# Attention's output and the state-space stage in one function: inverse sums spread by TensorE, constants loaded beside, carries copied by GpSimd

**Profiler page.** One profiled execution on the slowest core, in us unless ns is written; L12 is line 12 of the kernel. 1 busy time (PEld: TensorE's weight loads), 2 busy tenths in 40 slices (PEclk: granted clock), 3 DMA queues, 4 the chain that ended last, 5 costly groups with the idle time before them and its releaser, 6 DMA issues. The chain is left out here.

```text
span 3662.4 us, 70112 instructions
## 1 busy us (share of the span) xinstructions
PE 3278.9 (90%) x23937; PEld 1913.7 (52%) x23937; DVE 2919.9 (80%) x3000; ACT 2777.6 (76%) x4730; POOL 1540.9 (42%) x1253
## 2 busy tenths in 40 slices
PE   7699999999999999548999999999999999986798
PEld 4233333333333333234776676677766767765554
DVE  2689999999999999144999889998899889997122
ACT  2168888888888888415999888889988888986133
POOL 3100000000000000003888888888888888888000
PEclk9679999999999999868999999999999999999899
DMA  5420211202020200150111111111111111112322
GB/s 174 100 38 5 40 22 24 40 5 41 5 40 5 41 5 5 60 168 30 47 59 53 45 61 58 65 64 59 56 53 45 61 59 60 53 51 73 128 74 81
DMA packets 97543, 196.83 MB, mean 54 GB/s; under 512 B 18048, under 2 KB 33184, under 8 KB 95712
## 3 DMA queue, kind: packets, MB, share of 16 engines
q1 hardware_dynamic: 81616, 174.28, 17.3%
q10 hardware_dynamic: 14096, 14.29, 1.2%
q0 software_dynamic: 1536, 4.20, 0.6%
HBM read 140.82 MB, written 51.38 MB: 52 GB/s over the span
## 5 line engine op out<-in xcount | busy, mean ns | idle before, releaser
L988 POOL TENSOR_TENSOR m_g<-m_hs,m_cb 128x512 f32<-128x512 f32 x1024 | 1294.7, 1287 | 209.1 <-DVE m_hs L1286 197.2
L575 DVE TENSOR_REDUCE a_mx<-a_ps_m 128x2 f32<-128x1024 f32 x1024 | 1241.6, 1223 | 78.1 <-PE a_ps_m L433 58.7
L551 ACT ACTIVATE a_probs<-a_ps_s 128x512 f32<-128x512 f32 x2048 | 1110.7, 596 | 192.3 <-PE a_ps_s L463 138.6
L1286 DVE TENSOR_TENSOR_SCAN m_hs<-m_da,m_carry,m_ps_x 128x512 f32<-128x512 f32 x768 | 956.7, 1270 | 101.6 <-PE m_ps_x L1061 58.7
L433 PE MATMUL a_ps_m<-a_k,a_q 48*128 48x512 f32 x2048 | 765.3, 466 | 34.6 <-DMA a_q<-q_scr 20.1
L463 PE MATMUL a_ps_s<-a_q,a_k 50*128 50x512 f32 x2048 | 764.0, 454 | 13.6 <-DVE a_mx L575 5.8
L1061 PE MATMUL m_ps_x<-m_ident,m_bu 128*128 128x128 f32 x4096 | 638.2, 279 | 102.8 <-DVE m_hs L1286 91.0
L1204 ACT ACTIVATE m_da<-m_delta,m_a_cur 128x512 f32<-128x512 f32 x1024 | 720.5, 713 | 3.5 <-DVE m_hs L1286 3.4
L1061 PEld LDWEIGHTS m_ps_x<-m_ident,m_bu 128*128 128x128 f32 x4096 | 485.0, 143 | 440.0 <-issue 320.7
L470 PE MATMUL a_ps_o<-a_probs,a_v 128*32 128x256 f32 x8192 | 661.6, 395 | 11.8 <-ACT a_o L538 8.8
L1189 ACT ACTIVATE m_bu<-m_dut,m_bt 128x512 f32<-128x512 f32 x896 | 639.3, 714 | 25.5 <-PE m_ps_x L1061 25.3
(11 more groups left out here) (134 smaller groups left out, 2255.3 us busy)
## 6 DMA issues: line engine op xcount, KB each, us to landing
m_cb<-c_scr SPq DMA_DIRECT2D x128, 512.0 KB, 3.7
y_scr<-m_ysb SPq DMA_DIRECT2D x16, 1024.0 KB, 6.7
ffn_y<-y_scr SPq DMA_DIRECT2D x16, 1024.0 KB, 10.2
a_k<-k_scr SPq DMA_DIRECT2D x96, 128.0 KB, 6.6
a_q<-q_scr SPq DMA_DIRECT2D x96, 128.0 KB, 8.7
q_scr<-p_partsq SPq DMA_DIRECT2D x16, 512.0 KB, 3.3
k_scr<-p_partsk SPq DMA_DIRECT2D x16, 512.0 KB, 3.3
m_xn<-xn_scr SPq DMA_DIRECT2D x16, 512.0 KB, 5.0
```

The lines of the kernel that those rows point to most:

```text
L551: nc.scalar.activation(probs[:, t % PR, HEADS[j]], turned(i), ACT.Exp, scale=float(DK) ** -0.5).then_inc(exped, 1)
L575: nc.vector.reduce_max(mx[:, i:i + wide], ps_m[:, b:b + wide], AX.X).then_inc(m_maxed, 1)
L988: nc.gpsimd.tensor_tensor(g[:, t % NG], hs[:, t % NHS], cb[:, quarter % 2, n % CQ], ALU.mult).then_inc(g_ok, 1)
L1286: nc.vector.tensor_tensor_scan(hs[:, t % NHS, rev], da[:, t % NDA, rev], ps_x[:, t % NX, rev], carry[:, n, i:i + 1] if p else 0.0, ALU.mul ...
```

**Timings so far.**

| | before |
|---|---|
| time, median of 3 runs | 3686.49 us (3682.69 to 3690.24) |
| the profiled execution's own time | 3664.22 us |
| span of its trace | 3662.4 us |
| TensorE matmul busy | 3278.9 us (90%) |
| VectorE busy | 2919.9 us (80%) |
| ScalarE busy | 2777.6 us (76%) |
| GpSimd busy | 1540.9 us (42%) |

**Computes.**

```python
attn = softmax(Q @ K.T / sqrt(16)); o = attn @ V      # per head; the sums are divided out later
h  = o @ wo + bo                                      # attention's output
x  = layernorm(h)
xh, z = split(x @ in_w.T)                             # state-space block, once forward, once backward
xc = silu(conv_b + causal_conv(xh, 4 taps))
dt, Bm, Cm = split(xc @ xproj_w.T)
delta   = softplus(dt @ dt_w.T + dt_b)
deltaA  = exp(delta * -exp(A_log))                    # "decay", 512 channels x 16 states
deltaBu = delta * xc * Bm
for t:  h_t = deltaA_t * h_(t-1) + deltaBu_t ;  y_t = sum over states of h_t * Cm_t
y = (y + xc * D) * silu(z) ;  return y @ out_w.T
h = h + forward + backward
```

**Modification.**

`attention_out` and `mamba` become one function with two blocks of engine programs and a barrier between them; the first block's buffers are given back and the second block's large rings take their place. In the first block the inverse sums no longer go through memory: for each chunk two matmuls with a 0/1 matrix `spread` put them on the rows of their heads in PSUM, and VectorE multiplies from there. The first block's loops over chunks are unrolled, with one `ps_t` and one `ps_i` buffer. The state-space constants, the taps, `a_cur` and the first two `xn` chunks are loaded or made in the first block. In the second block the ring of decays has nine buffers where it had seven, the slots of several fills and copies are moved by one to three, the SiLU from slot 24 to 26, and the carry is copied by GpSimd after its product of each fourth tile.

```diff
-NDA, NHS, NG, NBU = 7, 8, 5, 3
+NDA, NHS, NG, NBU = 9, 8, 5, 3
...
-        PE_AT = {XH: (-13, -12), XH + 1: (-7, -6), XH + 2: (-5, -4), XH + 3: (-2, -1),
+        PE_AT = {XH: (-12, -11), XH + 1: (-6, -5), XH + 2: (-4, -3), XH + 3: (-2, -1),
...
-                 DELTA: (37,), DELTA + 1: (37,), DELTA + 2: (43,), DELTA + 3: (43,),
-                 Z + 3: (49, 50), DUT: (53,), DUT + 1: (54,), DUT + 2: (55,), DUT + 3: (56,)}
+                 DELTA: (37,), DELTA + 1: (37,), DELTA + 2: (44,), DELTA + 3: (44,),
+                 Z + 3: (50, 51), DUT: (54,), DUT + 1: (55,), DUT + 2: (56,), DUT + 3: (57,)}
...
-        ACT_AT = {XH: -7, XH + 1: -1, XH + 2: 1, XH + 3: 3, YT: 10, YT + 1: 15, YT + 2: 19, YT + 3: 23, SILU: 24,
-                  Z: 27, PROJ: 33, Z + 1: 35, BT: 36, Z + 2: 39, SOFTPLUS: 43, SOFTPLUS + 1: 49,
-                  Z + 3: 55, DUT: 58, DUT + 1: 59, DUT + 2: 60, DUT + 3: 61}
+        ACT_AT = {XH: -6, XH + 1: 0, XH + 2: 2, XH + 3: 4, YT: 13, YT + 1: 18, YT + 2: 22, YT + 3: 25, SILU: 26,
+                  Z: 28, PROJ: 33, Z + 1: 35, BT: 36, Z + 2: 39, SOFTPLUS: 44, SOFTPLUS + 1: 50,
+                  Z + 3: 56, DUT: 59, DUT + 1: 60, DUT + 2: 61, DUT + 3: 62}
...
-                  DELTA: 37, DELTA + 1: 38, JOIN: 41, JOIN + 1: 42,
-                  DELTA + 2: 43, DELTA + 3: 44, JOIN + 2: 47, JOIN + 3: 48}
-        DU_AT = {42: (0, 1), 48: (2, 3)}
+                  DELTA: 37, DELTA + 1: 38, JOIN: 42, JOIN + 1: 43,
+                  DELTA + 2: 44, DELTA + 3: 45, JOIN + 2: 48, JOIN + 3: 49}
+        DU_AT = {43: (0, 1), 49: (2, 3)}
...
+# first block, sync
+                for n in range(CHUNKS):
+                    b, c, buf = n // NC, n % NC, n % 2
+                    if n >= 2:
+                        sp.wait_ge(on_ok, ONE + n - 1)
+                    for m in range(KD):
+                        src = o_scr.rearrange("(b g) h r s -> b (g h) r s", b=B)[b, m * heads:(m + 1) * heads, :, c * CH:(c + 1) * CH]
+                        sp.dma_start(o_in[:, buf, m], src[:, 0:DK]).then_inc(in_ok[buf], 16)
+                    if n == 1:
+                        load_constants()
+                for s in range(2):
+                    sp.wait_ge(x_stored[s], ONE + 16)
+                    load_xn(s)
...
+# first block, tensor
+                def spread_inverse(n):
+                    b, c = n // NC, n % NC
+                    rows = slice(c * B * H, (c + 1) * B * H)
+                    heads = P // DK
+                    for m in range(KD):
+                        first = b * H + m * heads
+                        last = nc.tensor.matmul(ps_i[:, m], spread[rows, first:first + heads].rearrange("p h d -> p (h d)"), sums[rows, :],
+                                                start=True, stop=True)
+                    last.then_inc(inv_ps, 1)
...
+                spread_inverse(0)
+                for n in range(CHUNKS + 1):
+                    if n < CHUNKS:
+                        pe.wait_ge(on_ok, ONE + n + 1)
+                        if n + 1 < CHUNKS:
+                            spread_inverse(n + 1)
+                        project(n)
+                    if n:
+                        transposes(n - 1)
...
+# first block, vector
+                    nc.vector.tensor_tensor(o_n[:, n % 2], o_in[:, n % 2], ps_i[:, :, :], ALU.mult).then_inc(on_ok, 1)
...
+                nc.vector.reduce_max(pick[:, :], ident.rearrange("p (c n) -> p n c", n=B * H), AX.X).then_inc(pick_ok, 1)
+                dve.wait_ge(pick_ok, ONE + 1)
+                nc.vector.tensor_copy(spread[:, :, :], pick[:, :, None].to_broadcast([P, B * H, DK])).then_inc(spread_ok, 1)
+                dve.wait_ge(sums_in, ONE + 16 * NC)
+                nc.vector.reciprocal(sums[:, :], sums[:, :]).then_inc(inv_ok, 1)
+                dve.wait_ge(ow_in, ONE + 32)
+                for n in range(CHUNKS + 1):
+                    if n < CHUNKS:
+                        scale(n)
+                    if n:
+                        norm(n - 1)
+                    if n == 2:
+                        dve.wait_ge(w_in, 16 * 16)
+                        make_taps()
...
+# second block, gpsimd, after the product of tile t
+                    if i == ND - 1 and p < NC - 1:
+                        first = t % NHS - (ND - 1)
+                        nc.gpsimd.tensor_copy(carry[:, n, :], hs[:, first:first + ND, 0 if z else CH - 1]).then_inc(carry_ok, 1)
...
+# second block, vector
                     if t >= NHS:
                         dve.wait_ge(g_ok, t - NHS + 1)
+                        if i == 0 and where((t - NHS) // TILES)[2] < NC - 1:
+                            dve.wait_ge(carry_ok, carries(t - NHS))
                     if p and i == 0:
-                        dve.wait_ge(carry_ok, (s // NC * (NC - 1) + p - 1) * DS + n + 1)
+                        dve.wait_ge(carry_ok, carries(t - TILES))
...
-                    if i == ND - 1 and p < NC - 1:
-                        first = t % NHS - (ND - 1)
-                        dve.wait_ge(h_ok, t + 1)
-                        nc.vector.reduce_max(carry[:, n, :], hs[:, first:first + ND, end:end + 1], AX.X).then_inc(carry_ok, 1)
```

More of the change, by code:

```diff
@@ L613, in batch_chunks @@
                 yield b, j * 2 + buf, b * NC + j * 2 + buf, buf
[L616 to L751, removed]
-                    dve.wait_ge(t_ps, ONE + n - buf)
-                    normalize(nc, dve, h[:, buf], stats, mv, std[:, :], rstd[:, :], xn[:, buf], (step, mv_ok, std_ok, xn_ok), n)
-                dve.wait_ge(sums_in, ONE + 16 * NC)
-                nc.vector.reciprocal(sums[:, :], sums[:, :]).then_inc(inv_ok, 1)
-                dve.wait_ge(w_in, ONE + 32)
-                in_steps(dve, scale, norm)
@@ L820, in mamba @@
         ps_a = pb("ps_a", [P, NA, CH], FP32)
+        o_w = ob("w", [P, KD, D], FP32)
+        o_bias = ob("bias", [P, D], FP32)
+        eps = ob("eps", [P, 1], FP32)
+        o_in = ob("in", [P, 2, KD, CH], FP32)
+        pick = ob("pick", [P, B * H], FP32)
+        spread = ob("spread", [P, B * H, DK], FP32)
+        sums = ob("sums", [P, CH], FP32)
+        o_n = ob("n", [P, 2, KD, CH], FP32)
+        h = ob("h", [P, 2, 4, D], FP32)
+        h_xn = ob("xn", [P, 2, 4, D], FP32)
+        xt = ob("xt", [P, 2, KD, CH], FP32)
+        stats = ob("stats", [P, 4, 6], FP32)
+        mv = ob("mv", [P, 4, 2], FP32)
+        std, rstd = ob("std", [P, 4], FP32), ob("rstd", [P, 4], FP32)
+        ps_h = ps_y.rearrange("p (a t) (k d) -> p a (t k) d", a=2, d=D)
+        ps_t, ps_i = ps_x, ps_a
         cleared, ident_ok = sem("m_cleared"), sem("m_ident_ok")
@@ L888, in evacuated, with load_xn, load_win_x @@
                 eng.wait_ge(taken, takes[u, j])
+        def load_xn(s):
+            z, b, p, c = where(s)
+            if s >= 2:
+                nc.sync.wait_ge(filled, number[s - 2, Z + NTB - 1] + 1)
+            nc.sync.dma_start(xn[:, s % 2], xn_scr[b, :, c * CH:(c + 1) * CH].rearrange("(k p) s -> p k s", p=P)
+                         ).then_inc(xn_in[s % 2], 16)
+        def load_win_x(z):
+            if z:
+                nc.sync.wait_ge(filled, number[STEPS // 2 - 1, XH + ND - 1] + 1)
+            nc.sync.dma_start(win[:, :, 0:DI], win_t[z][:, 0:DI].rearrange("(k p) m -> p k m", p=P)).then_inc(win_x, 16)
@@ new lines, in load_win_z, with store_c, make_du @@
+        def load_win_z(z):
+            if z:
+                nc.sync.wait_ge(filled, number[STEPS // 2 - 1, Z + NTB - 1] + 1)
+            nc.sync.dma_start(win[:, :, DI:2 * DI], win_t[z][:, DI:2 * DI].rearrange("(k p) m -> p k m", p=P)).then_inc(win_z, 16)
+        def store_c(s):
+            nc.sync.wait_ge(taken, takes[s, PROJ])
+            nc.sync.dma_start(c_scr[s % 2], proj[X_C:X_C + DS, s % 2]).then_inc(c_out, 16)
+        def make_du(s, dts):
+            nc.gpsimd.wait_ge(delta_ok, s * ND + dts[-1] + 1)
+            nc.gpsimd.wait_ge(x_ok, s + 1)
+            if s:
+                nc.gpsimd.wait_ge(filled, number[s - 1, DUT + NTB - 1] + 1)
+            for dt in dts:
+                last = nc.gpsimd.tensor_tensor(du[:, dt], delta[:, s % 2, dt], xc[:, s % 2, dt], ALU.mult)
+            last.then_inc(du_ok, 1)
@@ new lines, in fill @@
+        def fill(s, j, part):
+            z, b, p, c = where(s if s < STEPS else 0)
+            q, f = s % 2, number[s, j]
+            bank = ps_a[:, f % NA]
+            first, final = part == 0, part == parts[j] - 1
+            if f >= NA and first:
+                evacuated(nc.tensor, f - NA)
+            if j < CONV:
+                if j == XH and first:
+                    nc.tensor.wait_ge(xn_in[q], 16 * (s // 2 + 1))
+                    nc.tensor.wait_ge(win_x, 16 * (z + 1))
+                last = nc.tensor.matmul(bank, win[:, part, j * P:(j + 1) * P], xn[:, q, part], start=first, stop=final)
+            elif Z <= j < DUT:
+                tb = j - Z
+                if first:
+                    nc.tensor.wait_ge(win_z, 16 * (z + 1))
```

(251 more changed lines are left out.)

229 lines of the change are left out of this document (35 added, 194 removed).

**Outcome.** The edit saved 1.2% of the run time.

The changed kernel takes 3642.91 us (median of 4 runs, 3628.71 to 3655.40), the kernel before 3688.36 us: ratio 0.9877, 95% interval 0.9847 to 0.9907, so 45 us faster. The traced execution of the changed kernel is the slowest of its four (3655.4 us) and that of the kernel before, at 3664.2 us, is quicker than all four of its timed runs (from 3682.7 us), so that the two traces lie only 9 us apart. Attention, whose code is the same, ends 14.2 us later in the trace after (1524.9 us for 1510.7), with 140 us at half TensorE clock for 106.

What follows compares the result with a forecast made beforehand. It took VectorE as the scan stage's engine nearest its limit, though not always last. Output stage 33, carry 22 and decays 13 us summed to 68 us less: 3618 us, range 3585 to 3655.

Steps and rivals of the forecast that it cites:

- the output stage: Attention's output up to the state-space stage's start: 39 us sooner, counted as 33 because constants' loads delay the third chunk's input.
- The sum for this stage: Output stage: first multiplication about 1530, eight steps, taps 4.8 us, about 13 for norm, store and barrier; end near 1607.
- Its step of 6.8 us: Output stage: VectorE's time for one chunk, read from 1543.06 to 1549.83; eight steps of 6.8 to 8 us were counted.
- 22 us for moving the carry off VectorE: Scan stage: 192 reductions of 159 ns and their waits, about 35 us, leave VectorE; 22 us counted as gain.
- 13 for the later slots and the longer ring: Scan stage: decays up to two tiles earlier, ScalarE's copies later, against 42.5 us of scans waiting for decays; 13 us gain.
- the premise that VectorE is the engine nearest its limit: Scan stage: VectorE nearest its limit but not always last, so 22 of about 35 us count.
- The rival: Scan stage: GpSimd copies over half a microsecond, scans lose some 50 us, output stage gains only 25: 3711 us; slower: 0.04.
- The ring: Scan stage: decays up to two tiles earlier, part of the 13 us counted with ScalarE's later copies.

**Why the prediction was right in the total and wrong in the scan stage.**

**The total.** The prediction forecast 68 us less, 3618 us (3585 to 3655). Measured were 45 us less, 3643 us. The direction held, and the range, 70 us wide, took in a miss of 25 us.

**The main cause of the gain is the output stage**, forecast at 33 us. With the output stage alone changed the kernel took 3646.5 us beside 3685.0 before: 34 to 39 of the 45 us, by ratio or by medians. For each chunk two matmuls put the inverse sums in PSUM, and VectorE's wait ahead of the eight multiplications fell from 38.7 to 8.1 us. With the constants moved back behind the barrier, the first scan still came 28.5 us sooner after attention's end than before; the constants beside add 8 to 14. No run has the spread without the unrolled loops and the earlier `xn` loads, so that the 28.5 us are the spread's is argued from the 30.6 us of waiting that went. TensorE's time at half clock (1.2 of 2.4 GHz) in this stage fell too, from 113 to 65 us, and what that is worth was not separated.

The sum for this stage held: from the first multiplication to the state-space stage's first matmul it counts 77 us, and 78.2 passed (1545.89 to 1624.13). That is partly luck. Its step of 6.8 us was read from a multiplication to the transposes behind it; the multiplications themselves lay 5.7 to 14.0 us apart before and 5.2 to 12.7 after.

**The step that failed is the scan stage's term, 22 us for moving the carry off VectorE plus 13 for the later slots and the longer ring, added up as if the two were independent.** The changed kernel lies only 4 to 15 us under the output stage alone (two sets of runs, by medians or by ratios), with overlapping intervals. Each half gains alone: the carry's move 9 us with the old slots (not resolved), the new slots and ring 23 us with the carry on VectorE (3623.7 us). That would make 32, near the 35 forecast. Together they do not add up: on top of the new slots the carry's move cost 12 to 19 us (3623.7 to 3635.6 and 3642.9), where it should have gained; here too the intervals overlap.

The 22 us rest on the premise that VectorE is the engine nearest its limit, if not always the last. Before, all four engines were about as busy, TensorE most of all by its records (us, then busy time and count of PE, PEld, DVE, ACT, POOL, granted clock, DMA share, GB/s):

```profile
2200.00:2600.00 400.00, 372.20 (x2442) 282.27 (x2441) 360.75 (x380) 356.42 (x571) 351.40 (x276) 0.99 0.18 59
```

With only the carry moved, 28 us of reductions left VectorE between 1775 and 3375 us and its scans waited 18 us more for TensorE's `ps_x`, with 82 and 78.5 us at half clock among the scans. With the output stage alone, then with the carry moved as well:

```profile
DVE m_hs L1316 <- PE m_ps_x L1207: 91.5, 189, 1.3
...
DVE m_hs L1322 <- PE m_ps_x L1211: 109.9, 209, 1.9
```

**What the two halves lose together the runs put down to VectorE's scaling `m_bu` in slots 41 and 49, beside GpSimd, and a lower clock of TensorE behind it.** A slot is one of the 64 tiles of a step; VectorE makes eight of a step's 64 scalings, and in slots 41 to 50 also six of its twelve other instructions for the next step. Timeline of the changed kernel, slot 41 of step 4:

```profile
2170.04 0.20 POOL L1192 COPY m_carry<-m_hs 128x4 f32<-128x4 f32 x1
2170.19 2.53 POOL L1187 TENSOR_TENSOR m_g<-m_hs,m_cb 128x512 f32<-128x512 f32 x2
...
2170.67 2.33 DVE L1303 TENSOR_SCALAR m_bu<-m_dut,m_bt 128x512 f32<-128x512 f32 x1
...
2172.92 1.21 DVE L1322 TENSOR_TENSOR_SCAN m_hs<-m_da,m_ps_x 128x512 f32<-128x512 f32 x1
...
2174.27 1.02 PE L1211 MATMUL m_ps_x<-m_ident,m_bu 128*128 128x128 f32 x4 [2.11 <-DVE m_hs L1322]
```

The scaling takes 0.46 us alone. Here it ends 0.3 us after the two products that GpSimd runs behind a carry copy; the next scan is late, and TensorE stands 2.11 us. What follows, by stretches (us, then busy time and count of PE, PEld, DVE, ACT, POOL, granted clock, DMA share, GB/s):

```profile
2104.80:2171.00 66.20, 62.32 (x418) 47.44 (x417) 57.88 (x58) 59.75 (x95) 58.02 (x55) 1.00 0.15 49
2171.00:2174.20 3.20, 1.16 (x11) 0.92 (x9) 3.20 (x3) 3.20 (x6) 1.71 (x2) 1.00 0.49 174
2174.20:2181.00 6.80, 6.73 (x24) 4.90 (x25) 5.37 (x7) 4.00 (x7) 6.24 (x6) 0.51 0.00 0
```

For 6.8 us TensorE runs at 1.2 GHz (granted 0.51 of 2.4). Slots 41 to 55 of the changed kernel took 24.6 and 25.2 us in the steps without either, 26.4 to 26.7 with 6.8 us at half clock, 27.1 to 27.8 with a scaling of 2.1 to 2.4 us as well, 29.3 and 30.2 with one of 3.80 and 3.95.

Four traces run the changed scan code: the changed kernel twice, with the constants moved back, and with a ring of seven. In their steps 0 to 14 together 24 scalings took over 2 us. All 24 lie in steps that copy a carry, none in the three of fifteen that copy none; all 24 steps had 6.8 us at half clock, as against 14 of the other 36. The scans took 1651.5 us with three such scalings, 1658.6 with five, and 1666.0 and 1670.2 with eight. None was over 2 us in steps 0 to 14 before, or with either set of slots and the carry on VectorE; without any carry one was (2.18 us). The collision itself is not new: in step 15 one scaling took 3.3 us before, too.

What these scalings cost was then measured. With the two of slots 41 and 49 given to ScalarE the kernel took 3599.2 us, 36 to 44 less than as it stood, with 24 us at half clock among the scans for 85 to 92. With two others given to it, of slots 9 and 17, it took 3627.2, its ratio no other than the changed kernel's. So it matters which two are moved. Not shown is that the lengthening of these two by the carry copies is all of the loss: the edit takes them off VectorE whole, also the 1.15 us that the one in slot 49 takes with the carry on VectorE, and it ended 24 us below the new slots with the carry there. It was not run with the carry on VectorE. How the loss divides between stall and clock is read from the steps only.

The Trainium skill, page "SBUF — State Buffer", section "Who interferes with whom", has VectorE and GpSimd share a port pair that whoever comes first holds for a whole instruction; it names a VectorE instruction with two SBUF inputs as one that contends with GpSimd's reads. The traces agree on that: written as a tensor_tensor of two SBUF tiles the scaling took up to 4.2 us, while VectorE's join (the last step of the softplus), which has one input in PSUM, kept 0.73 us or less where GpSimd was busy all through. They differ on how long it lasts: a scaling of the changed kernel that took 3.80 us was held through three GpSimd instructions in a row, not one.

**The rival** of the prediction, copies of over half a microsecond that fill GpSimd, did not come true: a copy took 207 ns on average and GpSimd still waited 159.7 us for scans. What harm there was came by when GpSimd is busy, and not by how much.

**The ring** did nothing that shows: with seven decays the changed kernel took 3636.4 us, with nine 3635.6 and 3642.9.

What stays open is why the clock falls in one step and not in the next. Long scalings are not needed for it: the output stage alone, with none over 1.5 us in those slots of steps 0 to 14, had 82 us at half clock among its scans, and the kernel before, with the same scan code, 55.

**What to carry to other kernels.**

Before work is moved to an engine with time to spare, look at what the neighbour does in the same slots: behind copies of 0.2 us on GpSimd a VectorE instruction took up to 2.4 us where it took 0.7 to 0.9 in other steps, on the path. Take a change of several parts apart: here one part alone (3623.7 us) came out below the whole (3635.6 and 3642.9). Sum a stage by slots, and count VectorE's saving only where VectorE is last.

**What was not expected of the hardware.**

- VectorE can wait out an unbroken run of GpSimd instructions: a scaling that takes 0.46 us alone took 3.80 us beside a product and two `m_du` multiplications that followed each other without a pause, and ended 0.28 us after the last.
- The two matmuls of the spread took 3.75 us at the start of the output stage, where the granted clock is at its lower level, and 1.98 us later; the first multiplication waited 4.15 us for them.
- Executions of the same attention code differed by up to 25.5 us (end at 1504.6 to 1530.1 us) with 102 to 150 us of it at half clock.
